# Causal attention stage: part of one head's preparation moves to other half quarters

## The diff under test

The work itself stays the same; the slots in which it is queued change, with the waits that belong to it.

- Projections of head h + 2: two per slot in slots 9 to 12 (before: slots 9 to 15), in two PSUM banks by turns (made_bank).
- Maxima 0 to 7 of the next head: in slots 13 to 17 (before: 14 to 17), from slot 16 on one per slot. Maxima 8 to 15 stay.
- Cosines: both in slot 13 (before: 16 and 17). Square sums: slots 16 and 17 (before: 18 and 19).
- Scaling: both in slot 5 (before: 5 and 8). Low parts: slots 8 and 9 (before: 9 and 11).
- ScalarE: high parts in slots 6 to 8, squares in 13 and 14, high queries in 14 and 16.
- GpSimd: sines in slots 13 to 16 (before: 16 to 19), the inverse roots in slot 18 of the same head (before: slot 0 of the next).
- Transposes: the first half of q, the first half of k, and only then the second halves, so that maximum 0 needs two of them.

```diff
@@ -150,15 +150,15 @@
     ST, MX, PB, OB, XB = 0, 2, 5, 6, 7
     ident16, identb, mask = const["ident16"], const["identb"], const["mask"]
 
-    MAXIMA = {14: (1, (0, 1)), 15: (1, (2, 3)), 16: (1, (4, 5)), 17: (1, (6, 7)), 18: (1, (8,)), 19: (1, (9,)),
+    MAXIMA = {13: (1, (0, 1)), 14: (1, (2, 3)), 15: (1, (4, 5)), 16: (1, (6,)), 17: (1, (7,)), 18: (1, (8,)), 19: (1, (9,)),
               0: (0, (10,)), 1: (0, (11,)), 2: (0, (12,)), 4: (0, (13,)), 6: (0, (14,)), 7: (0, (15,))}
     MAX_BANK = (0, 1, 2, 0, 0, 0, 2, 0) + (0,) * 8
     TURN_MAX = {18: (1, 0), 0: (0, 1), 3: (0, 2), 9: (0, 3)}
     DENOMINATOR = {2: (-1, 3), 6: (0, 0), 8: (0, 1), 14: (0, 2)}
     OUTPUT = {4: (-1, 3), 7: (0, 0), 10: (0, 1), 16: (0, 2)}
-    PROJECT = {9: (0,), 10: (1,), 11: (2,), 12: (3,), 13: (4, 5), 14: (6,), 15: (7,)}
+    PROJECT = {9: (0, 1), 10: (2, 3), 11: (4, 5), 12: (6, 7)}
     TURN = {11: 0, 12: 1, 13: 2, 15: 3, 17: 4, 19: 5}
-    TURNED_COLS = (("q_hl", 0, 0), ("q_hl", 1, 0), ("k_hh", 0, 3 * HD), ("k_hh", 1, 3 * HD), ("k_lm", 0, 2 * HD), ("k_lm", 1, 2 * HD))
+    TURNED_COLS = (("q_hl", 0, 0), ("k_hh", 0, 3 * HD), ("q_hl", 1, 0), ("k_hh", 1, 3 * HD), ("k_lm", 0, 2 * HD), ("k_lm", 1, 2 * HD))
 
     ADDS = [QG * g + QG - 1 for g in range(GROUPS)]
 
@@ -213,7 +213,7 @@
 
         def made_bank(h, n):
 
-            return MX + n % 4 if h == 0 else PB - (n == 5)
+            return MX + n % 4 if h == 0 else PB - n % 2
 
         block = ctx.enter_context(nc.Block())
         if loads:
@@ -263,11 +263,11 @@
             def for_maximum(h, j):
 
                 if j in (0, 8):
-                    pe.wait_ge(turn_out, 6 * h + (3 if j == 0 else 4))
+                    pe.wait_ge(turn_out, 6 * h + (2 if j == 0 else 4))
                 wait(pe, m_taken, NT * h + (0, 0, 0, 1, 4, 5, 5, 6)[j] if j < 8 else NT * h + j)
-                if j in (2, 6) and is_head(h + 1):
-                    pe.wait_ge(raw_out, NT // 2 * (h + 1) + j + (4 if j == 2 else 2))
-                    pe.wait_ge(V_out, NT // 2 * (h + 1) + j + (4 if j == 2 else 2))
+                if j == 2 and is_head(h + 1):
+                    pe.wait_ge(raw_out, NT // 2 * (h + 2))
+                    pe.wait_ge(V_out, NT // 2 * (h + 2))
                 for c in range(j // CHUNK + 1):
                     tiles = min(CHUNK, j + 1 - CHUNK * c)
                     bank = ps[:, MX + MAX_BANK[j] + c, :]
@@ -322,7 +322,7 @@
 
                 if n == 0:
                     wait(pe, m_taken, NT * (h - 1))
-                free = NT // 2 * h + (n - 3 if h == 0 else n - (n == 5))
+                free = NT // 2 * h + (n - 3 if h == 0 else max(n - 1, 0))
                 wait(pe, raw_out, free)
                 wait(pe, V_out, free)
                 for a in range(2):
@@ -338,7 +338,7 @@
                 if n == 0:
                     pe.wait_ge(lo_ready, 2 * h + 1)
                     wait(pe, y_added, GROUPS * h - 2)
-                elif n == 2:
+                elif n == 1:
                     pe.wait_ge(hi_ready, 3 * h + 3)
                 elif n == 3:
                     wait(pe, den_summed, GROUPS * h - 1)
@@ -441,7 +441,7 @@
             def high_queries(h, half):
 
                 cols = slice(half * T // 2, (half + 1) * T // 2)
-                act.wait_ge(turn_out, 6 * h + half + 1)
+                act.wait_ge(turn_out, 6 * h + 2 * half + 1)
                 nc.scalar.activation(q_hm[h % 2][0:HD, cols], q_hl[h % 2][0:HD, cols], ACT.Copy).then_inc(qm_out, 1)
 
             def maximum_row(h, g):
@@ -468,12 +468,12 @@
                         projected_out(h + 2, n)
                 if slot in TURN and is_head(h + 1):
                     turned_out(h + 1, TURN[slot])
-                if slot in (16, 17) and is_head(h + 2):
-                    squares(h + 2, slot - 16)
-                if slot in (8, 9, 10) and is_head(h + 1):
-                    high(h + 1, slot - 8)
-                if slot in (14, 18) and is_head(h + 1):
-                    high_queries(h + 1, slot // 18)
+                if slot in (13, 14) and is_head(h + 2):
+                    squares(h + 2, slot - 13)
+                if slot in (6, 7, 8) and is_head(h + 1):
+                    high(h + 1, slot - 6)
+                if slot in (14, 16) and is_head(h + 1):
+                    high_queries(h + 1, slot // 16)
 
             for h in range(-2, HEADS + 1):
                 for q in range(NQ):
@@ -580,17 +580,19 @@
                         if j % QG == QG - 1:
                             split_maximum(h + ahead, j // QG)
                 if is_head(h + 2):
+                    if slot == 13:
+                        cosines(h + 2, 0)
+                        cosines(h + 2, 1)
                     if slot in (16, 17):
-                        cosines(h + 2, slot - 16)
-                    if slot in (18, 19):
-                        square_sums(h + 2, slot - 18)
+                        square_sums(h + 2, slot - 16)
                 if is_head(h + 1):
                     if slot in (1, 3):
                         rotate(h + 1, slot // 2)
-                    if slot in (5, 8):
-                        scale(h + 1, slot // 8)
-                    if slot in (9, 11):
-                        low(h + 1, slot // 10)
+                    if slot == 5:
+                        scale(h + 1, 0)
+                        scale(h + 1, 1)
+                    if slot in (8, 9):
+                        low(h + 1, slot - 8)
 
             for h in range(-2, HEADS + 1):
                 for slot in range(2 * NQ):
@@ -633,10 +635,10 @@
                     for kt in (QG * r + 2 * (slot % 2), QG * r + 2 * (slot % 2) + 1):
                         if kt > 0:
                             add(h, g, kt)
-                if slot in (16, 17, 18, 19) and is_head(h + 2):
-                    sines(h + 2, slot // 18, slot % 2)
-                if slot == 0 and is_head(h + 1):
-                    inverse_roots(h + 1)
+                if slot in (13, 14, 15, 16) and is_head(h + 2):
+                    sines(h + 2, slot // 15, (slot + 1) % 2)
+                if slot == 18 and is_head(h + 2):
+                    inverse_roots(h + 2)
 
             fillings = [(unit[:], 1 / M_UNIT)]
             for n in range(2):
```

## The computation

```python
def _L0_attn_ref(x, wqkv, wo, q_norm_w, k_norm_w):      # x 1 x 2048 x 128
    q, k, v = split(einsum('btc,oc->bto', x, wqkv), 3)  # to 16 heads of 64
    q, k = _rmsnorm(q, q_norm_w), _rmsnorm(k, k_norm_w)
    q, k = _rope(q, cos, sin), _rope(k, cos, sin)
    attn = einsum('bhtd,bhsd->bhts', q, k) * 64 ** -0.5
    attn = softmax(where(causal, attn, -inf))
    out = einsum('bhts,bhsd->bhtd', attn, v)
    return einsum('bte,ce->btc', out.reshape(B, T, 1024), wo)
```

## The kernel as it stood

| what | value |
|---|---|
| median of 3 runs | 3244.12 us |
| lowest, highest | 3239.31, 3250.0 us |
| the profiled execution | 3241.41 us, span 3239.7 us |
| mean granted TensorE clock | 0.954 |
| whole span: PE, DVE, ACT, POOL busy | 88%, 71%, 54%, 64% |
| 480 to 540 us, in the causal stage: PE, DVE, ACT, POOL busy of 60 us | 53.83, 41.97, 37.73, 51.22 us |
| granted clock in that stretch | 1.00 |
| denominator reductions (L518, four a head) from 120 to 1030 us | 57 |

### Profiler output for the unedited kernel

The page is one execution under the profiler, slowest core; times in us unless marked ns, Lnnn a source line. Parts: engine busy times, 40 slices in busy tenths (PEclk is TensorE's granted clock), DMA queues, the critical chain, the costliest instruction groups (busy, mean ns, idle before and its releaser), DMA issues. The chain is left out here.

```text
span 3239.7 us, 51853 instructions
## 1 busy us (share of the span) xinstructions
PE 2844.2 (88%) x18128; PEld 1358.2 (42%) x18128; DVE 2311.4 (71%) x3159; ACT 1752.4 (54%) x3590; POOL 2070.9 (64%) x1562
## 2 busy tenths in 40 slices
PE   3899889889989577777768999999999999999698
PEld 2445445444544244445532333333333333333466
DVE  5776777677666277467557777777777777777587
ACT  3556656665665256446524555555555555555487
POOL 4788888888888455335424666666666666666332
PEclk8999999999999789889878999999999999999799
DMA  4000000000000211011000000000000000000000
GB/s 86 1 1 1 1 1 1 1 1 1 1 1 1 50 24 27 24 25 26 17 16 1 1 1 1 1 1 1 1 1 1 1 1 1 1 1 1 21 20 26
DMA packets 45811, 31.55 MB, mean 10 GB/s; under 512 B 24654, under 2 KB 38528, under 8 KB 45568
## 3 DMA queue, kind: packets, MB, share of 16 engines
q1 hardware_dynamic: 45568, 28.43, 3.8%
HBM read 17.94 MB, written 1.05 MB: 6 GB/s over the span
## 5 line engine op out<-in xcount | busy, mean ns | idle before, releaser
L1588 POOL TENSOR_TENSOR at_acc_pool<-at_acc_pool,at_pT 128x512 f32<-128x512 f32 x576 | 771.3, 1339 | 381.5 <-ACT at_pT L1461 362.2
L1461 ACT ACTIVATE at_pT<-ps 128x512 f32<-128x512 f32 x1024 | 556.2, 595 | 448.8 <-PE ps L1379 448.8
L627 POOL TENSOR_TENSOR at_acc<-at_acc,at_pT 128x512 f32<-128x512 f32 (+3 forms) x512 | 626.6, 1224 | 140.2 <-ACT at_pT L400 83.4
L1493 DVE TENSOR_REDUCE at_negm<-ps 128x1 f32<-128x2048 f32 x256 | 586.7, 2292 | 139.1 <-PE ps L1360 135.2
L1388 PE MATMUL ps<-at_pT,V 128*64 128x512 f32 x2048 | 495.9, 605 | 0.7 <-ACT at_pT L1461 0.7
L400 ACT ACTIVATE at_pT<-ps 128x512 f32<-128x512 f32 (+3 forms) x640 | 307.3, 533 | 244.5 <-PE ps L241 172.9
L499 DVE TENSOR_REDUCE at_negm<-ps 128x1 f32<-128x128 f32 (+15 forms) x256 | 325.4, 1281 | 102.7 <-PE ps L276 102.5
L1378 PE MATMUL ps<-at_q_hh,k_hl 128*128 128x512 f16 x1024 | 392.3, 383 | 0.6 <-ACT at_pT L1461 0.6
L1379 PE MATMUL ps<-at_q_ml,k_uh 128*128 128x512 f16 x1024 | 389.1, 380 | 0.0
L259 PE MATMUL ps<-at_pT,at_V 128*64 128x512 f32 (+3 forms) x1280 | 282.2, 544 | 0.6 <-ACT at_pT L400 0.6
L274 PE MATMUL ps<-at_k_hh,at_q_hl 128*128 128x512 f16 (+3 forms) x640 | 160.9, 350 | 83.2 <-DVE at_negm L499 82.0
(11 more groups left out here) (251 smaller groups left out, 5757.2 us busy)
## 6 DMA issues: line engine op xcount, KB each, us to landing
loc_vs<-loc_v SPq DMA_DIRECT2D x64, 128.0 KB, 2.3
moe_w<-L_ffn_w SPq DMA_DIRECT2D x16, 256.0 KB, 3.0
loc_wqkv<-L_ffn_wqkv SPq DMA_DIRECT2D x3, 768.0 KB, 5.3
wo<-L_attn_wo SPq DMA_DIRECT2D x2, 512.0 KB, 9.2
wq<-L_attn_Wq SPq DMA_DIRECT2D x2, 512.0 KB, 5.5
WoD<-L_attn_Wo SPq DMA_DIRECT2D x2, 512.0 KB, 6.0
out<-x SPq DMA_DIRECT2D x4, 256.0 KB, 2.3
loc_h<-xf SPq DMA_DIRECT2D x8, 127.0 KB
```

The lines of the kernel that those rows point to most:

```text
L627: pool.tensor_tensor(mine[:, cols], first[:, cols], pT[(s + kt) % RING][:, cols], ALU.add).then_inc(added, 1)
L1461: nc.scalar.activation(pT[kt % RING][:], ps[:, ST + kt % 2, :], ACT.Exp).then_inc(probs_ready, 1)
L1493: nc.vector.tensor_reduce(negm[u % 2][:, m:m + 1], ps[:, MX:MX + 4, :].rearrange("p b n -> p (b n)"), AX_X, ALU.max, negate=True).then_inc ...
L1588: pool.tensor_tensor(mine[:], first[:], pT[b][:], ALU.add).then_inc(added["pool"], 1)
```

## Measured

Run time went up by 0.99%.

The changed kernel takes 3274.61 us (median of 4, 3272.31 to 3277.28) where the kernel before takes 3242.6 us in the same rounds: 1.0099 times as long, with a 95% interval of 1.008 to 1.0119. It is 32 us slower; 24 us less were forecast. The last output matmul of the causal stage starts at 1125.57 us where it started at 1091.60, 34.0 us later, so that practically all of the difference lies in this stage.

What follows compares the result with a forecast made beforehand. TensorE was taken to bound the causal stage; 1.9 us per head over 14.25 heads gives 27 us, about 24 after first and last heads and ScalarE: 3244 - 24 = 3220 us, range 3196 to 3243 us.

Steps and rivals of the forecast that it cites:

- one gain, at VectorE's maxima: Causal stage: TensorE's wait for VectorE's maxima, 5.1 us per head, falls to about 3.2, gaining 1.9 us per head.
- a few us lost to ScalarE: Something lost to ScalarE; with the partly filled first and last heads it takes the gain from 27 to about 24 us.
- the way to the other side: Slots 11 to 14 crowd ScalarE, up to 2 us per head; GpSimd delays last sums: about 3255 us; slower had 0.08.
- the cosines leave the backlog: VectorE's queue between the maxima of a head: 2 x 1.22 = 2.44 us of cosines are taken out of it.
- The idle stretch of VectorE: In one head VectorE stands idle for 8.69 us just before maximum 0; the maxima were to start a slot earlier.
- the first and last heads: Their pipeline is only partly filled; with something lost to ScalarE, they lower the gain from 27 to about 24 us.

## Looking back

### Why the prediction was wrong

**The main cause.** The change put GpSimd's inverse roots (one instruction of 5.4 us) into slot 18, ahead of the last two sums of the head, and the sines into slots 13 to 16. TensorE takes the transposes for that head's last denominator from its queue in slot 2 of the next, and they need those sums: it waited 3.22 us there in nearly every head, 46.9 us over the stage where the kernel before has 2.9. With the roots alone put back to slot 0 of the next head, the kernel took 3225.7 us instead of 3274.6, and with the roots left in slot 18 but cut to half their width (those of the keys left out) 3215.1 us. Behind these waits TensorE's clock fell, and its matmuls took 22 us longer in all.

**The books of the profiled executions, changed kernel less kernel before.** From 60 to 1150 us TensorE waits for GpSimd at the denominators 46.9 - 2.9 = 44.0 us more; for VectorE's maxima 46.1 - 82.0 = 35.9 us less; for ScalarE at the transposed maxima 8.7 - 2.9 = 5.8 us more, and at the projections 21.8 - 19.6 = 2.2 us more; 4.5 us at the denominators that no engine accounted for are gone. Up to the last output of the stage TensorE's busy time grew from 937.75 to 959.78 us, by 22.0, with the same 6336 matmuls. The sum is 44.0 - 35.9 + 5.8 + 2.2 - 4.5 + 22.0 = 33.6 us, against 34.0 us by which that output came later.

**The step that failed: what the move of the roots does.** The sum of the prediction had one gain, at VectorE's maxima, and a few us lost to ScalarE; the sines and roots had no term. They stood only in the way to the other side, where ScalarE falls behind with the exponentials and GpSimd delays the last sums of a head; its price was 3255 us, and a slower kernel was given 8 in 100. The half of it that concerns GpSimd came. The 5.4 us of the roots had not been set beside the room ahead of the denominator, though the kernel before shows both:

```profile
531.50 1.31 POOL L627 TENSOR_TENSOR at_acc<-at_acc,at_pT 128x256 f32<-128x256 f32 x2
...
535.44 5.43 POOL L613 TENSOR_TENSOR at_rinv<-at_rms,minus_half 128x32 f32<-128x32 f32 x1 [0.17 <-DVE at_rms L548]
```

```profile
538.46 0.60 PE L303 MATMUL ps<-ident,at_acc 128*128 128x128 f32 x4
```

The last sums end at 531.50 + 1.31 = 532.81 us and TensorE starts their transposes at 538.46: 5.65 us of room for roots of 5.43 us, so that they would have fitted by 0.2 us, had nothing else moved. The rest of the change takes from this room. It is 4.75 us with only the moves on TensorE, VectorE and ScalarE (sums done at 530.51 us, transposes at 535.26), and 2.97 us with the early sines as well (528.80 and 531.77 us). That leaves 5.43 - 2.97 = 2.46 us of wait; and the sums behind the roots then ran beside VectorE's rotation and took 2.40 us where they take 1.32 without it, 1.08 us more. Together this is 3.54 us, against a measured wait of 3.22:

```profile
556.97 1.22 DVE L554 TENSOR_TENSOR at_rot<-at_rot,at_sinp 128x1024 f32<-128x1024 f32 x1
```

**The price of that way was also too low, by the clock.** Behind the wait the granted clock reads 0.76 over 7 us, right after 4 us in which TensorE was busy for 0.78; the mean from 180 to 1000 us is 0.97 against 1.00. The 1280 value matmuls (L259) took 294.0 us instead of 282.2 and the 640 of the maxima (L274) 168.7 instead of 160.9. The Trainium skill, page "TensorE: Matmul & The Clock Gate", section "What's actually happening", says that the array's clock has two states, 2.4 GHz when it has been busy and 1.2 GHz after it has been idle; the trace agrees in kind, with the fall behind the wait. The long wait is enough for a fall, but not needed: with half the roots it was gone, and the mean clock was 1.00 again; with all of GpSimd's part put back it was gone too, and the clock still fell in four heads, each time around waits for VectorE of about 1.08 and 0.68 us. Waits of 1.08 and 0.69 us in another head of that kernel brought no fall. Which short waits bring one these runs do not settle.

**The roots or the sines?** The two together, in the main. With both back the kernel takes 3237.6 us; with only the roots early 3246.2; with only the sines early 3225.7; with both early 3274.6. The early roots cost 8.6 us with late sines and 48.9 us with early ones. (The median with both back also holds the falls of the clock just told. By the start of the stage's last output in the profiled executions the two costs are 13.7 and 50.5 us.) With the sines late and the roots early the wait at the denominator was 0.54 us a head instead of 3.22, as the roots began 1.6 us earlier against TensorE's work and the sums behind them took 1.1 us less. With early roots of half the width (16 of 32 columns, 2.9 us) the wait was gone and the time 3215.1 us. So it is a matter of the whole queue ahead of the last sums, and of some 3 us in it.

**What held in part: VectorE's maxima.** That their wait would shrink was right. The prediction gave 1.9 us per head of 5.1. With the roots alone put back, and so without a wait for GpSimd that hides the rest, it fell from 82.0 to 62.6 us over 16 heads, 1.2 us per head. The reason given first, that the cosines leave the backlog, did not hold. They moved to between maxima 1 and 2 and took 3.74 us there, beside GpSimd's first sine, instead of 2.44. Maxima 4 and 5 then waited 1.08 and 0.50 us, where the kernel before had 1.62 us at maximum 5, with no cosine in front of it: VectorE was adding an output (1.12 us) there, and the first cosine came 1.5 us later. In the timelines of one head each, the gain is at maxima 8, 10 and 11, whose waits of 0.29, 0.85 and 1.06 us are gone; the square sums, which stood ahead of the reductions that maxima 10 and 11 wait for, now come earlier. A wait of 0.81 us at maximum 15 is new. The idle stretch of VectorE was not filled: in the changed kernel it still stands 8.53 us before maximum 0.

**ScalarE: no danger, but a term too small.** The wait of the scores for the exponentials is 7.5 us over the stage before and after, with two projections a slot, so that the 2 us per head of the way to the other side did not come. But TensorE's waits for ScalarE at the transposed maxima and the projections grew by 5.8 and 2.2 us, and stayed so with the roots put back. The prediction had left 3 us, from 27 to 24, for this and for the first and last heads together.

**Is it TensorE's wait in its order or GpSimd's load?** With the early roots kept and the denominator a slot later, the wait for GpSimd fell to 3.8 us and the time to 3245.2 us. So it is TensorE's place in the order that makes GpSimd's lateness hurt. But that placement brought its own waits for VectorE, 13.2 and 5.8 us, and did not reach the 3225.7 us of the roots put back.

### What to carry to other kernels

When work moves in a queue, list for every engine what now stands behind it and who needs that next: an instruction of 5.4 us on an engine that is busy for 85% of the stage needs a place behind the sums that TensorE will ask for, however idle the slot looks. Making the first engine faster shortens the slack of all others, so slack must be read against the new time, not the old one: here a room of 5.65 us in the old kernel was 2.97 us in the new one. A new wait of TensorE should be priced above its length, since the clock can fall behind it: here 44 us of waits came with 22 us of longer matmuls.

### What the runs showed of the hardware

- VectorE's cosines (two inputs in SBUF) took 1.22 and 1.21 us one by one and 3.74 us a pair when GpSimd's first sine and sums ran beside them; the sine then took 2.25 us instead of 1.26, and two sums 3.48 us instead of 2.68. In the kernel before, two sums beside the second cosine took 3.46 us while the cosine kept its 1.21. The Trainium skill, page "SBUF — State Buffer", section "SBUF: two separate sides", says that GpSimd and a VectorE instruction with two inputs in SBUF share one pair of ports under an exclusive lock, and that the one that comes second is blocked for the whole instruction; the longer times, now on one side and now on both, agree with that.
- GpSimd's power over 128 x 32 elements took 5.43 us and over 128 x 16 elements 2.90 us: half the columns, about half the time.
- The lower clock came behind a wait of 3.2 us in 13 of 14 heads. In the kernel with all of GpSimd's part put back it also came in four heads, every second one from 514 us on, each time around waits of about 1.08 and 0.68 us.
